# A wait on the scaled rows at every scatter instead of at every fourth

**Profile.** The page is one execution under the profiler, slowest core; times in us unless marked ns, Lnnn a source line. Parts: engine busy times, 40 slices in busy tenths (PEclk is TensorE's granted clock), DMA queues, the critical chain, the costliest instruction groups (busy, mean ns, idle before and its releaser), DMA issues.

```text
span 507.0 us, 10744 instructions
## 1 busy us (share of the span) xinstructions
PE 424.1 (84%) x2755; PEld 344.4 (68%) x2755; DVE 366.0 (72%) x1205; ACT 346.7 (68%) x981; POOL 346.9 (68%) x393
## 2 busy tenths in 40 slices
PE   5779999989999988999946876510899999999994
PEld 3336666657676664877735765510799999999994
DVE  4388999989898986558705565474377787878885
ACT  2647788898988888778754472720477777777773
POOL 0147799998999889440662556465287878878785
PEclk9959999999999999999987878555799999999999
DMA  5657666555556442400110111012987776777730
GB/s 152 150 144 164 147 148 145 124 147 125 134 147 157 118 111 63 147 1 1 38 49 23 37 39 47 32 44 84 251 222 195 207 196 199 203 194 203 203 109 24
DMA packets 44668, 62.42 MB, mean 123 GB/s; under 512 B 6702, under 2 KB 30129, under 8 KB 42560
## 3 DMA queue, kind: packets, MB, share of 16 engines
q1 hardware_dynamic: 40000, 52.92, 41.6%
q0 software_dynamic: 4320, 8.47, 4.8%
q10 hardware_dynamic: 288, 0.34, 0.2%
HBM read 48.45 MB, written 13.71 MB: 123 GB/s over the span
## 4 chain that ended last, share of the span: by engine, by line
PE 41%; POOL 22%; issue 16%; DVE 8%; another core or an unknown queue 5%; DMA 3%; ACT 3%; SPq 2%; ACTq 0%; DVEq 0%; POOLq 0%
PE bank L707 14%; PE bank L692 13%; POOL states L1674 12%; PE bank L379 4%; POOL slab L1680 4%; POOL row_buffers L1665 3%; POOL x_sb L1692 3%; PE bank L355 2%; PE bank L392 2%; PE bank L698 2%; PE bank L970 1%; DMA kv<-values_by_head 1%; PE bank L995 1%; ACT row_buffers L445 1%
## 5 line engine op out<-in xcount | busy, mean ns | idle before, releaser
L573 POOL DMA_INDIRECT expert_regions<-row_buffers,row_i x64 | 63.2, 987 | 59.8 <-DVE row_i L559 32.7
L834 POOL DMA_INDIRECT out_rows<-x_sb x71 | 71.2, 1003 | 32.6 <-issue 25.6
L707 PE MATMUL bank<-ew,x_sb 128*128 x568 | 79.4, 283 | 0.1
L1674 POOL TENSOR_TENSOR states<-states,queries 128x1024 f32<-128x1024 f32 x32 | 75.0, 2367 | 5.2 <-DVE states L1511 5.2
L692 PE MATMUL bank<-x_sb,slab 128*128 128x128 f32 x568 | 77.0, 280 | 1.2 <-DMA slab<-in_slabs 0.7
L1511 DVE TENSOR_TENSOR_SCAN states<-bank,kv 128x512 f32<-128x512 f32 x64 | 72.9, 1202 | 0.1
L692 PEld LDWEIGHTS bank<-x_sb,slab 128*128 128x128 f32 x568 | 70.7, 196 | 1.8 <-DMA slab<-in_slabs 1.0
L707 PEld LDWEIGHTS bank<-ew,x_sb 128*128 128x128 f32 x568 | 68.8, 191 | 2.6 <-issue 0.3
L970 PE MATMUL bank<-states,con 128*128 128x256 f32 x256 | 60.7, 382 | 0.4 <-DVE row_buffers L1527 0.4
L970 PEld LDWEIGHTS bank<-states,con 128*128 128x128 f32 x256 | 47.7, 191 | 7.9 <-issue 2.0
L788 DVE TENSOR_SCALAR x_sb<-bank,slab 128x128 f32<-128x128 f32 x142 | 42.8, 343 | 12.6 <-PE bank L692 12.6
(11 more groups left out here) (188 smaller groups left out, 899.4 us busy)
## 6 DMA issues: line engine op xcount, KB each, us to landing
slab<-in_slabs SPq DMA_DIRECT2D x71, 258.0 KB
kv<-values_by_head SPq DMA_DIRECT2D x32, 512.0 KB, 6.2
x_sb<-expert_regions SPq DMA_DIRECT2D x71, 65.0 KB
x_sb<-in_x SPq DMA_DIRECT2D x32, 128.0 KB, 6.1
values_by_head<-row_buffers SPq DMA_DIRECT2D x16, 256.0 KB, 2.1
out_rows<-x_sb POOLq DMA_INDIRECT x71
expert_regions<-row_buffers,row_i POOLq DMA_INDIRECT x64
expert_regions<-pad_record SPq DMA_DIRECT2D x9, 65.0 KB, 5.9
```

The source lines that it names most:

```text
L573: pool.indirect_dma_start(out=regions, out_offset=bass.IndirectOffsetOnAxis(ap=row_i[:, q, g:g + 1].bitcast(U32), axis=0), in_=rec[:, ring ...
L707: ins = pe.matmul(bank[6 + s][:, 0:D], c_ht[:, s, c * P:(c + 1) * P], ew2[:, bass.ds(e * HC + c * D, D)], start=(c == 0), stop=(c == HC - 1))
L834: pool.indirect_dma_start(out=out, out_offset=bass.IndirectOffsetOnAxis(ap=c_id[:, q:q + 1].bitcast(U32), axis=0), in_=c_y[:, q, :], in_of ...
L1674: pool.tensor_tensor(half, half, queries[:, s, :].unsqueeze(1).to_broadcast([P, VL, T]), ALU.mult).then_inc(q_applied, 1)
```

**Timings so far.**

| | us |
|---|---|
| median of 3 runs | 511.84 |
| lowest, highest | 510.32, 512.4 |
| the profiled execution, its own time | 508.82 |
| its span in the trace | 507.0 |
| GpSimd busy, of the span | 346.9 (68%) |
| scatters of phase B (L573), busy | 63.2, 64 of 987 ns |
| idle of GpSimd just before them | 59.8 |
| first and last start of a scatter | 241.8, 349.7 |

**Computes.**

```python
def reference(...):
    # x: 32 x 256 x 128, f32
    x = _layernorm(x + _L0_attn_ref(x, ...))     # gated linear attention, then a gelu layer
    x = _layernorm(x + _L0_ffn_ref(x, ...))
    return x

def _L0_ffn_ref(x, gate_w, gate_b, w1, b1, w2, b2):      # E = 8 experts, K = 2
    scores = jax.nn.softmax(jnp.einsum('bsd,de->bse', x, gate_w) + gate_b, axis=-1)
    topk_s, topk_i = jax.lax.top_k(scores, K)
    onehot = jax.nn.one_hot(topk_i, n_exp, dtype=scores.dtype)
    wf = jnp.einsum('bske,bsk->bse', onehot, topk_s).reshape(-1, n_exp)
    xf, out = x.reshape(-1, Dx), 0
    for i in range(n_exp):
        wi = wf[:, i:i + 1]
        y = jax.nn.relu(xf * wi @ w1[i] + b1[i]) @ w2[i] + b2[i]
        out = jnp.where(wi > 0, y, out)          # the last expert chosen wins
    return out.reshape(Bx, Sx, Dx)
```

**Change tried.** Each scatter now waits for the count of `ln3_norm` that its own tile brings. Before, the first of each four waited for the count of all four. The number of scatters, their order and the waits on landings are the same.

```diff
                 for g in range(tiles(q)):
-                    if g % 4 == 0:
-                        pool.wait_ge(ln3_norm, 4 * BATCHES[q][0] + g + 4)
+                    pool.wait_ge(ln3_norm, 4 * BATCHES[q][0] + g + 1)
                     if g >= TURNS[q] > 1:
                         pool.wait_ge(scattered[q][g % 2], 16 * (g // 2))
                     pool.indirect_dma_start(
```

**Estimate beforehand.** GpSimd, running the 20 scatters of batches 4, 5 and 6, was taken as the bound. Ten new waits of 0.51 us made 5.1 us, less 0.4 left 4.7, added to 511.8: 516.5 us, between 511.4 and 519.5.

**After the run.** The kernel now needs 1.9% less time.

| | before | after |
|---|---|---|
| median, us | 511.68 (10 runs, 505.9 to 514.33) | 500.73 (10 runs, 497.66 to 502.96) |
| ratio after / before | | 0.981, 95% interval 0.977 to 0.985 |
| the profiled execution, its own time | 508.82 | 503.39 |
| its span | 507.0 | 501.6 |
| first start of a scatter | 241.8 | 244.0 |

The kernel became 1.9% faster. The two profiled executions differ by only 5.4 us, but in them all of it is already there when the last scatter starts. Phase C's first load needs the last scatter and the last of eight pad blocks, which SyncE writes one after the other from the moment at which the row numbers of batch 6 are ready. Before, both landed within 0.6 us of each other, the pads last; after, the pads had landed 7.6 us before the last scatter.

A forecast was written before the change was run, and what follows sets the result against it.

The forecast's parts named there:

- The change can win nothing: Late batches: asking for fewer rows gains nothing, since batch 5's are written by 330.57 us and its first scatter starts at 334.13.
- The scatters of batches 4 to 6 bound the stretch: From 322.07 us on GpSimd runs the 20 scatters of these batches nearly back to back, so it bounds this stretch.
- A wait instruction of its own costs 0.51 us, ten times over: Paced scatters of batches 4 and 5: ten get a second wait, at 0.51 us each, 5.1 us in all.
- the 0.4 us that the prediction took off: GpSimd's 1.59 us wait for a landing at 332.86 us: a slower pace may cover part, credited as 0.4 us.
- The price is on the path to the end: End of phase B: the added 4.7 us all delays phase C, as a later last scatter delays everything behind it.
- The tie: Last pad block lands at 352.81 us; last scatter ends on GpSimd at 350.69 and must still land, so they about tie.
- The strongest way to the other side: Extra waits pass while the scatter before still runs; time stays at 511.8 us; chance of within 0.5%: 0.26.

**Why the prediction was wrong.**

The prediction was 516.5 us, slower; the kernel took 500.73 us against 511.68, ratio 0.981 (0.977 to 0.985). The time lay below its range, and on the other side.

**The main cause of the measured outcome.** GpSimd sends the rows of 64 tiles to their experts in DRAM, one scatter for each tile, in seven batches; from the third of a batch on a scatter also waits for the landing of the one two before it (except in the last batch). The expert phase starts when all scatters and eight pad blocks have landed. While GpSimd starts scatters every 1.28 us, the semaphore updates of TensorE reach the other engines late, by up to 10.5 us in the kernel before. VectorE and ScalarE then stand idle for matmuls that have ended in the trace, and TensorE in turn for them: in the kernel before VectorE stood idle for 11.73 us ahead of one addition and TensorE for 5.97 us until that addition was done. The change stretches about every second start to some 1.8 us, because the landing's wait now stands alone ahead of the scatter and is often unmet. The sum of the delays over 0.5 us of these updates, between 241 and 345 us, falls from 70.6 to 19.3 us, and the waits without a named releaser from 34.1 to 8.7 us. The last row numbers are ready at 327.9 us instead of 341.9, and the last scatter starts 6.0 us and the expert phase's first load 6.6 us sooner in the profiled executions, in spite of the wider spacing. It is the spacing and not the wait: with an addition of 0.5 us on GpSimd ahead of every second paced scatter, and all waits as before, the kernel took 0.977 of the time before. With no landing's waits at all it took 1.021, and with the same addition in that kernel 0.978. It isn't TensorE's clock either: the mean granted clock from 241 to 325 us is 0.81 before and 0.79 after, 0.79 without landing's waits and 0.77 with the addition as well.

**"The change can win nothing."** This is the step that failed. It is true of the rows: with the wait kept at every scatter but for whole groups of four, the kernel still took 500.01 us. But from "nothing is won by asking for fewer rows" it went on to "nothing is won", and took the moment at which each batch's row numbers arrive as fixed. The trace before had a sign against this: VectorE idle for 11.73 us ahead of one addition, released by nobody that the trace could name, 10.6 us after the end, in the trace, of the matmuls that it reads. The prediction didn't ask what that was.

**The scatters of batches 4 to 6 bound the stretch.** Half right. They ran nearly back to back from 322.07 us, but the start of batch 4 hung on its row numbers, with GpSimd idle for 5.59 us. That start came 7.6 us sooner after the change, at 314.45, and the scatters from there on took 1.7 us longer (29.3 against 27.7): together the 6.0 us. A stretch is not bounded by an engine alone if the engine waits for another one at its entry.

**A wait instruction of its own costs 0.51 us, ten times over.** Mis-sized and misnamed. From the first scatter of batch 4 to the first of batch 6 the kernel before took 23.5 us (322.07 to 345.59) and the changed one 25.5 us (314.45 to 339.92), so the ten waits cost 2.0 us there and not 5.1, or 4.7 after the 0.4 us that the prediction took off. About every second one costs some 0.5 us, since after a stretched start the next landing is already there. And a lone wait costs that only while it is unmet: with the two waits of the change in the other order, the lone one is the long-met wait on the rows, starts stay 1.28 us apart, and the kernel took 521.7 us. The Trainium skill's page "Perfetto Trace Analysis", section "Identifying Dependency Chains", says that an instruction that waits on several engines may get semaphore instructions of its own ahead of it. The trace agrees: one of 0.02 us stands ahead of every scatter with two waits. Which of the waits is set apart decided 3.7% of the time here (1.018 against 0.981).

**The price is on the path to the end**, since the last scatter and the last pad block about tie. The tie was read rightly for the kernel before (352.2 and 352.8 us), but the pads are written from the moment at which the last row numbers are ready, so they moved too: after the change they landed at 338.5 us and the last scatter alone, at 346.1, held the expert phase up. What lies on the path depends on the row numbers again. With a wait on the rows at every scatter of batches 0 to 3 alone the kernel took 500.43 us, as with it everywhere (500.01), and there the pads landed last, 4.2 us behind the last scatter, so that the pace of the last scatters no longer set the end. With it from batch 4 on alone the kernel took 504.52 us, ratio 0.984, where the prediction's sum would give 516.5; its trace is 5.7 us ahead of the kernel before already where batch 4 starts, before any changed wait, and that stays unexplained.

**The strongest way to the other side**, as the prediction saw it, was that satisfied waits are free and the time stays at 511.8 us. The first part is right: with the change's two waits swapped, starts stay 1.28 us apart. But the time then wasn't that of before, and faster had no mechanism in the prediction at all.

**What stays open.** The runs show that spacing the scatters brings TensorE's updates in sooner, and that TensorE goes on while they are held: with the two waits swapped, four products that end some 0.9 us apart had their updates recorded within 0.15 us. They don't show on which path the updates wait, nor why only TensorE's do, nor whether it is the update or the writing of the result ahead of it that is held. A pause of the scatters isn't always what lets them out: the update that was 10.5 us late came at 268.79 us, between starts of scatters at 268.02 and 269.30. The size of the effect isn't settled either: late updates and time go together only roughly (19.3 us of them at 0.981, 35.6 at 0.977, 57.7 at 0.984, 60.1 at 0.998, 74.5 at 1.018, 103.9 at 1.021), from one execution each. Nor does the mere count of dense starts order the times: 37 at 0.976, 41 at 0.984, 33 at 0.998 and 40 before. How wide a gap is needed was not tried beyond three values: 1.46 us at every second start did nothing measurable, 1.65 and about 1.8 did all.

**What to carry to other kernels.**

Before an engine that issues many small indirect DMAs is called the bound, and its waits a cost, look at who waits without a named releaser in that stretch, and compare the moment at which that wait ends with the end of the work that it reads. If results that are done are seen late only while the DMAs are dense, try spacing them; a cheap filler instruction tests it, once the timeline shows that it really moved the starts (to 1.46 us wasn't enough here, to 1.65 was). And where an instruction has two waits, ask which of them rides on it and which stands alone: on GpSimd here only the lone, unmet one stretched the starts.

**What the runs showed of the hardware.**

- In the kernel before, semaphore updates of TensorE came up to 10.5 us after the end of the matmul in the trace while GpSimd started indirect DMAs of 128 rows every 1.28 us; VectorE's and ScalarE's came on time in the same stretch. With 71 indirect DMAs in phase C, at a median of 1.93 us from start to start, none of TensorE's 136 recorded updates was late. The Trainium skill's page "Perfetto Trace Analysis", section "Tensor Engine Instruction (MATMUL, LD_WEIGHTS)", says that the profiler computes a matmul's end and that the semaphore update is pushed only when PSUM has acknowledged the writes; so an end in the trace is no proof that the update is out, and here the two lay up to 10.5 us apart.
- With the two waits swapped, seven held updates came out together in a pause of the scatters: at 254.4 to 254.7 us, 1.9 to 2.3 us after a batch's last scatter had started.
- From the end of a lone wait on a landing to the start of the scatter behind it 0.72 us passed; a lone wait that was long met mostly left the usual 0.3 us between two scatters.
- GpSimd's fillers were partly hidden: 0.33 us of memset moved the next start by 0.18 us, 0.48 us of addition by 0.37.
